# LSTM, windowed attention, deformable convolution and block transform on one core: the value sums of four heads in one product, eight steps per linear layer

## The chip, the cores and the metric

One Trainium2 chip, one core of it. The metric is the device time of one launch in microseconds, the median of the runs of a kernel. Engines: PE (TensorE, matmul), PEld (its weight loads), DVE (VectorE), ACT (ScalarE), POOL (GpSimd), SP (SyncE, here a queue of DMAs).

## What is computed

The input x is 4 images of 32 channels and 96 x 96 pixels in fp32. Four residual layers follow, each on the normalised x (mean and variance of one channel):

```python
x = x + _L0_conv_ref(_gn(x), ...)   # windows: 8x8 queries, 14x14 keys, 4 heads of 8 channels
x = x + _L1_conv_ref(_gn(x), ...)   # LSTM along the last axis, hidden 128, then a linear layer
x = x + _L2_conv_ref(_gn(x), ...)   # deformable 3x3 convolution: offsets, bilinear samples, product
x = x + _L3_conv_ref(_gn(x), M)     # 8x8 block transform on both sides
```

In the attention the scores of 64 queries against 196 keys go through a softmax and weight the values (`out = einsum('bij,bjd->bid', attn, v)`). The LSTM has 96 steps for 96 rows of each image, four gates of 128. The deformable layer samples nine taps of each pixel at four corners.

## The kernel before

The 128 partitions hold four strips of 24 image rows times 32 channels. Every engine has its own hand-written instruction stream, and semaphores alone tie them. The stages follow each other in all streams: attention of images 0 and 1, LSTM of the pair 0 and 1, `prepare(0)` (offsets and sample table), attention 2, `prepare(1)`, attention 3, LSTM of the pair 2 and 3, `prepare(2)`, block transforms of 0 and 1, `prepare(3)`, transforms of 2 and 3.

**Attention** of one image is a loop over 24 units `U` (a group `G` of a block row's half, a strip `b`), and three steps `s` in each, 72 steps. PE in a step: `fill` (scores of a unit ahead, for the row maxima), `turned_scores` (scores with keys on partitions, two blocks), `sums` of two blocks, and sometimes a projection. `sums` (line 1358) multiplies the exponentials `pt` with the values `v`: per block two chunks of 98 keys and four heads, eight fp32 products whose stationary side is 98 x 9 (8 values and a column of ones for the divisor), with 64 moving columns. Head `h` writes the partitions from 32h on of `pv_ps`. An fp32 product is two MATMUL and two LDWEIGHTS records in the trace, so a step has 32 of each. DVE copies the sums of a whole unit from PSUM once (`read_sums`, line 956), ACT computes the exponentials (line 648).

**LSTM** of a pair is a loop over 96 steps with one chain per image (`a`). After each four steps `linear` (line 1459) puts them through the linear layer, four products of 96 columns per image, and DVE adds the result (line 1080).

**Deformable layer.** `prepare` makes the table and, in `offsets` (line 1508), the offset convolution in three chunks `m` of two halves, 9 products of 384 columns each half; ACT reads them (line 750) and DVE computes indices and weights (`pixel_math`). The samples of an image are 72 sampling units. POOL issues nine gathers per unit (line 565) into a ring of six; DVE weighs and adds the corners (lines 854, 856, 859) and turns the result (line 863); PE convolves three units at a time (`convolve`, line 1262).

**What sets the order.** The sampling units are spread over the other stages: every stream calls `point()` at the same places (once per attention step, once per LSTM step, and so on), and `due_units()` is a hand-written table that says how many units DVE has done by which point; PE's convolutions follow two points later. POOL runs on its own, up to six units ahead of DVE's `reduced`.

```python
stages = ((2 * (6 + 3 * NU) + W + TABLE_POINTS + 3, 0),
          (6 + 3 * NU, 42), (TABLE_POINTS + 3, 52),
          (6 + 3 * NU, 93), (W, 128), (TABLE_POINTS + 3, 137), ...
```

So 42 units are done by the end of attention 2, 52 by the end of `prepare(1)`, 93 by the end of attention 3, 128 by the end of the second LSTM and 137 by the end of `prepare(2)`, of 288.

## Time and profile before

| | |
|---|---|
| median of 3 runs | 5245.94 us (5235.35 to 5256.99) |
| profiled execution | 5222.64 us |
| its span, first to last instruction | 5220.7 us |
| PE, PEld busy | 2376.3 us, 1928.8 us |
| DVE, ACT busy | 2133.6 us, 997.4 us |
| POOL busy | 2584.3 us |
| granted PE clock, mean | 0.641 |

No engine is busy for more than half of the span. The share of an engine is an average over stages that differ, so the stages have to be read one by one: the first gather is issued at 942.4 us, and from there on POOL's gathers run beside everything else.

### The profile page before, as it was taken

The numbers are of one execution on the slowest core, as the hardware profiler recorded it, in microseconds if no ns is written. First come the engines' busy times: TensorE is split into PE (matmuls) and PEld (weight loads), VectorE is DVE, ScalarE is ACT, GpSimd is POOL, SyncE is SP. The second block draws the span as 40 slices with busy tenths as digits, with TensorE's granted clock in tenths as the row PEclk, the third lists the DMA queues.
The fourth block names the chain that finished last, engine by engine and source line by source line (L and its number), as shares of the span: only waits on it lengthen the run. The fifth ranks groups of instructions, "written<-read, shape, count | busy, mean of one in ns | idle before, by whom it ended". The sixth has DMA issues, their size and how long they took to land.

```text
span 5220.7 us, 60707 instructions
## 1 busy us (share of the span) xinstructions
PE 2376.3 (46%) x23456; PEld 1928.8 (37%) x23456; DVE 2133.6 (41%) x4275; ACT 997.4 (19%) x2358; POOL 2584.3 (50%) x2615
## 2 busy tenths in 40 slices
PE   5878798555554454565576666123101200200102
PEld 4757687333433243443465664112101200100101
DVE  4757555444443544443444445314311421321322
ACT  3646444222211121221222222001000000000000
POOL 1000000455556645555444455666776677577574
PEclk9868899655665656555677677556555555555555
DMA  5545200333331233331221112113111111111121
GB/s 185 156 126 154 65 1 12 112 112 88 86 92 47 88 114 107 93 94 50 64 65 32 30 35 88 42 52 102 51 52 42 46 52 49 46 52 49 37 52 40
DMA packets 192004, 373.49 MB, mean 72 GB/s; under 512 B 58958, under 2 KB 88782, under 8 KB 191710
## 3 DMA queue, kind: packets, MB, share of 16 engines
q0 software_dynamic: 82944, 170.04, 12.5%
q1 hardware_dynamic: 106100, 197.38, 12.3%
q8 instruction: 186, 3.05, 0.2%
q10 hardware_dynamic: 2672, 2.18, 0.1%
q14 instruction: 102, 0.84, 0.1%
HBM read 264.18 MB, written 104.33 MB: 71 GB/s over the span
## 4 chain that ended last, share of the span: by engine, by line
another core or an unknown queue 28%; issue 20%; PE 19%; DVE 15%; POOL 9%; ACT 3%; DMA 1%; SPq 0%; DVEq 0%; ACTq 0%; POOLq 0%
POOL got L565 9%; PE gates L1450 4%; DVE got L854 3%; PE bank L1368 3%; DVE mx L935 2%; PE bank L1262 2%; DVE red L856 1%; PE gates L1339 1%; ACT sig L721 1%; DVE prod L1106 1%; DVE samp L859 1%; PE bank L1303 1%; PE gates L1353 1%; PE gates L1438 1%
## 5 line engine op out<-in xcount | busy, mean ns | idle before, releaser
L565 POOL DMA_INDIRECT got<-sample_table,index x2592 | 2570.7, 992 | 2561.3 <-DVE index L1191 904.7
L1262 PE MATMUL bank<-turned,wout 128*128 128x96 f32 x1728 | 346.7, 376 | 1356.2 <-issue 740.5
L1262 PEld LDWEIGHTS bank<-turned,wout 128*128 128x128 f32 x1728 | 324.7, 285 | 1378.6 <-issue 837.5
L854 DVE TENSOR_TENSOR got<-got,weight 128x1152 f32<-128x1152 f32 x288 | 387.7, 1346 | 453.0 <-DMA got<-sample_table,index 450.5
L1450 PE MATMUL gates<-hist,whh 128*128 128x96 f32 x3040 | 481.5, 309 | 185.9 <-DVE hist L1112 98.9
L1450 PEld LDWEIGHTS gates<-hist,whh 128*128 128x128 f32 x3040 | 433.2, 219 | 223.5 <-DVE hist L1112 124.7
L935 DVE TENSOR_REDUCE mx<-gates 128x2 f32<-128x392 f32 x576 | 298.4, 556 | 508.7 <-remote 279.3
L1368 PE MATMUL bank<-pt,v 98*9 98x64 f32 x9216 | 313.6, 263 | 270.6 <-issue 269.9
L863 DVE STREAM_TRANSPOSE turned<-samp 128x288 f32<-128x288 f32 x288 | 137.8, 478 | 710.2 <-remote 575.4
L648 ACT ACTIVATE pt<-gates 98x512 f32<-98x512 f32 x384 | 225.8, 596 | 710.6 <-remote 398.7
L1368 PEld LDWEIGHTS bank<-pt,v 98*9 98x9 f32 x9216 | 194.7, 106 | 373.3 <-issue 352.5
L1106 DVE TENSOR_TENSOR prod<-sig,gc 128x192 f32<-128x192 f32 x384 | 136.2, 355 | 347.8 <-ACT sig L721 247.5
L588 ACT ACTIVATE std<-bank,eps 128x1 f32<-128x1 f32 x16 | 4.2, 261 | 1350.2 <-PE bank L1252 792.5
L1339 PE MATMUL gates<-kst,qst 96*128 96x196 bf16 x1152 | 205.3, 306 | 77.0 <-DVE mx L935 47.8
L1438 PE MATMUL gates<-xs,wa 128*128 128x192 bf16 x768 | 211.9, 276 | 53.9 <-ACT sig L721 24.4
L856 DVE TENSOR_TENSOR red<-got 128x576 f32<-128x576 f32 x288 | 218.3, 758 | 9.9
L1440 PE MATMUL gates<-ones,bw 96*128 96x192 bf16 x768 | 211.9, 276 | 1.4 <-issue 1.4
L1439 PE MATMUL gates<-xs,wb 128*128 128x192 bf16 x768 | 210.4, 274 | 2.4 <-issue 2.4
L1353 PE MATMUL gates<-qst,kst 98*98 98x128 bf16 x1536 | 184.5, 263 | 54.2 <-issue 44.2
L1508 PE MATMUL bank<-near,cw 128*128 128x384 f32 x432 | 164.5, 530 | 62.4 <-issue 52.7
L956 DVE COPY osb<-bank 128x384 f32<-128x384 f32 x96 | 52.5, 546 | 308.8 <-remote 203.5
L1353 PEld LDWEIGHTS gates<-qst,kst 98*98 98x98 bf16 x1536 | 153.7, 161 | 67.0 <-issue 52.3
(131 smaller groups left out, 3355.7 us busy)
## 6 DMA issues: line engine op xcount, KB each, us to landing
kst<-k_parts SPq DMA_DIRECT2D x96, 441.0 KB
got<-sample_table,index POOLq DMA_INDIRECT x2592
qst<-q_parts SPq DMA_DIRECT2D x96, 288.0 KB
k_parts<-kp SPq DMA_DIRECT2D x24, 882.0 KB
k_parts<-kp SPq DMA_DIRECT2D x24, 588.0 KB
q_parts<-qp SPq DMA_DIRECT2D x24, 576.0 KB
sample_table<-tab SPq DMA_DIRECT2D x8, 1568.0 KB
q_parts<-qp SPq DMA_DIRECT2D x24, 384.0 KB
```

Source lines behind the costliest of these rows:

```text
L565: pool.indirect_dma_start(out=got[:, uu % RING, n, :], out_offset=None, in_=tables[p], in_offset=bass.IndirectOffsetOnAxis(ap=at, axis=0)) ...
L648: act.activation(pt[:, n % SLOTS].rearrange("p a c n -> p (a c n)"), st_ps[n % SLOTS][0:HKEYS, :], ACT.Exp).then_inc(exp_done, 1)
L854: dve.tensor_tensor(corners, corners, w, ALU.mult).then_inc(weighted, 1)
L856: dve.tensor_tensor(red[:, :, :], got[:, slot, :, 0:2 * C], got[:, slot, :, 2 * C:4 * C], ALU.add).then_inc(reduced, 1)
L935: dve.tensor_reduce(mx[:, U % 2, j // 3, 2 * (j % 3):2 * (j % 3) + 2], s_ps[j % 2][:, 0:2 * KEYS].rearrange("p (k n) -> p k n", n=KEYS), A ...
L1262: mm = pe.matmul(out_ps[n % 2][:, at:at + GN], wout[:, tap, :], turned[:, k % 2, tap, :], start=(tap == 0), stop=(tap == NTAP - 1))
L1339: mm = pe.matmul(s_ps[j % 2][:, KEYS * k:KEYS * (k + 1)], qst[0:ROWS, U % KR, j // 3, blk].rearrange("p s q -> p (s q)"), kst[0:ROWS, U % ...
L1353: mm = pe.matmul(st_ps[n % SLOTS][0:HKEYS, at:at + P], kst[0:ROWS + 2, U % KR, pair, blk, HKEYS * chunk:HKEYS * (chunk + 1)], qst[0:ROWS + ...
L1368: mm = pe.matmul(pv_ps[32 * h:32 * h + D + 1, QS * blk:QS * (blk + 1)], v[:, G % 2, 2 * blk + chunk, j, h, :], pt[:, n % SLOTS, h // 2, ch ...
L1438: pe.matmul(gate(a, n), wa[:, w], xin, start=(n % 2 == 0), stop=False, skip_group_check=True)
L1440: mm = pe.matmul(gate(a, n), bw[0:96, w], ones[0:96, :], start=False, stop=(first == 0), skip_group_check=True)
L1450: mm = pe.matmul(gate(a, n)[:, h:h + W], whh[:, w], hist[:, a, (t - 1) % HIST, :], start=False, stop=True, skip_group_check=True)
```

## The change

**Value sums.** The tile `v` is laid out anew: for each chunk of keys a row of 128 columns holds four heads at a stride of 32 (8 values and a one each, and other chunks' values in between), so that one product with a 98 x 128 stationary side and 256 moving columns gives the sums of all heads against the exponentials of all heads. A step has four products instead of 16 (8 MATMUL records instead of 32). Only the four diagonal blocks (32 partitions x 64 columns) are used. A step of two blocks fills the whole bank `pv_ps`, so it is read after every step: DVE copies heads 0 and 1 (`read_low`), ACT heads 2 and 3 (`read_high`), two copies each, and `sums` of the next step waits for both. `osb` gets a fifth slot. The fill with ones covers the whole of `v` (4160 elements a partition instead of 384).

**LSTM.** `linear` takes eight steps at a time (192 columns), `hist` holds sixteen. Code for one joint chain is added but both entries of `JOINT` are False, so it makes no instruction. `whh` and `wlin` are loaded by SP before each LSTM, after the attention's space is free, and `ones` is set by DVE.

**Offsets.** ACT may read the first half while PE computes the second; a point stands after each half, so `prepare` has 10 points instead of 7.

**The table.** 47 units by the end of attention 2 (42 before), 55 by the end of `prepare(1)` (52), 101 by the end of attention 3 (93), 130 by the end of the LSTM (128), 138 by the end of `prepare(2)` (137). By stage that is 47, 8, 46, 29, 8 and then 150 units, where it was 42, 10, 41, 35, 9 and 151.

PE in the first steps of an attention, before; `bank<-pt,v` are the value sums, counts are products:

```order
L1321 MATMUL bank<-strip,wq 128x64 x6
L1368 MATMUL bank<-pt,v 9x64 x16
L1339 MATMUL gates<-kst,qst 128x196 x4
L1353 MATMUL gates<-qst,kst 98x128 x4
L1353 MATMUL bank<-qst,kst 98x128 x4
L1368 MATMUL bank<-pt,v 9x64 x16
```

and now:

```order
L1400 MATMUL bank<-strip,wq 128x64 x6
L1453 MATMUL bank<-pt,v 128x256 x4
L1418 MATMUL gates<-kst,qst 128x196 x4
L1432 MATMUL gates<-qst,kst 98x128 x4
L1432 MATMUL bank<-qst,kst 98x128 x4
L1453 MATMUL bank<-pt,v 128x256 x4
```

The place of the sums is the same; their number falls to a quarter and their columns rise fourfold.

DVE around the end of the first unit, before (`osb<-bank` copies the sums, `mx` are row maxima, `mparts` the maxima's parts):

```order
L935 TENSOR_REDUCE mx<-gates 128x2 x6
L944 TENSOR_SCALAR mparts<-bank 12x128
L946 SCALAR_TENSOR_TENSOR mparts<-bank,mparts 12x128
L956 COPY osb<-bank 128x6x8x8
L901 TENSOR_SCALAR strip<-x,rstd,shift 128x14x51
L935 TENSOR_REDUCE mx<-gates 128x2 x2
```

and now:

```order
L1004 COPY osb<-bank 32x2x8x8
L1005 COPY osb<-bank 32x2x8x8
L985 TENSOR_REDUCE mx<-gates 128x2 x2
L1004 COPY osb<-bank 32x2x8x8
L1005 COPY osb<-bank 32x2x8x8
L985 TENSOR_REDUCE mx<-gates 128x2 x2
L994 TENSOR_SCALAR mparts<-bank 12x128
L996 SCALAR_TENSOR_TENSOR mparts<-bank,mparts 12x128
L951 TENSOR_SCALAR strip<-x,rstd,shift 128x14x51
L1004 COPY osb<-bank 32x2x8x8
L1005 COPY osb<-bank 32x2x8x8
```

One large copy at the end of a unit has become two small ones at the head of each step, behind whatever DVE did in the step before, sampling units included.

ACT, a few steps on, before (`pt` are the exponentials):

```order
L648 ACTIVATE pt<-gates 98x512
L648 ACTIVATE pt<-bank 98x512
L620 ACTIVATE qp<-q 128x768
L648 ACTIVATE pt<-gates 98x512 x2
```

and now:

```order
L675 ACTIVATE pt<-gates 98x512
L675 ACTIVATE pt<-bank 98x512
L683 ACTIVATE osb<-bank 32x2x8x8
L684 ACTIVATE osb<-bank 32x2x8x8
L646 ACTIVATE qp<-q 128x768
L675 ACTIVATE pt<-gates 98x512 x2
```

ACT reads the other two heads behind the two exponentials of a step.

The diff, without the code of the joint chain:

```diff
 SLOTS = 3
+OSLOTS = J + 1
+VROW = C * HEADS
+VTILES = NB * 2 * J // 3
...
 CHUNK = max(b - a for a, b in CHUNKS)
-LIN = 4
+LIN = 8
 GATE_I = 512 - 2 * W
-HIST = 8
+JOINT = (False, False)
+HIST = 16
...
-    stages = ((2 * (6 + 3 * NU) + W + TABLE_POINTS + 3, 0),
-              (6 + 3 * NU, 42), (TABLE_POINTS + 3, 52),
-              (6 + 3 * NU, 93), (W, 128), (TABLE_POINTS + 3, 137),
-              (REST[0], 137 + REST[0]), (NT + 1, 153), (NT + 1, 156), (TABLE_POINTS, 160), (1, 161), (REST[1], 161 + REST[1]), (1, 170),
-              (REST[2], 170 + REST[2]), (1, 196), (REST[3], 196 + REST[3]), (NT + 1, 230), (REST[4] - FLUSH, B * UNITS), (FLUSH, B * UNITS))
+    stages = ((2 * (6 + 3 * NU) + W + PREP_POINTS, 0),
+              (6 + 3 * NU, 47), (PREP_POINTS, 55),
+              (6 + 3 * NU, 101), (W, 130), (PREP_POINTS, 138),
+              (REST[0], 138 + REST[0]), (NT + 1, 153), (NT + 1, 156), (TABLE_POINTS, 160), (2, 162), (REST[1], 162 + REST[1]), (2, 171),
+              (REST[2], 171 + REST[2]), (2, 196), (REST[3], 196 + REST[3]), (NT + 1, 230), (REST[4] - FLUSH, B * UNITS), (FLUSH, B * UNITS))
...
 TABLE_POINTS = 4
+PREP_POINTS = TABLE_POINTS + 2 * NCH
 FLUSH = 8
-REST = (13, 8, 25, 30, 58 + FLUSH)
+REST = (13, 7, 23, 30, 58 + FLUSH)
...
             qst = sb("qst", [P, KR, 2, NB, 2, QS], BF16, where=a0)
-            v = sb("v", [HKEYS, 2, NB * 2, J, HEADS, D + 1], where=a0)
+            v = sb("v", [HKEYS, 2, VTILES * VROW + C], where=a0)
...
             mparts = sb("mparts", [2 * NB, 2, 2, P], BF16, where=a0)
-            osb = sb("osb", [P, J, BLOCK * NB * BLOCK], where=a0)
+            osb = sb("osb", [P, OSLOTS, BLOCK * NB * BLOCK], where=a0)
...
             hist = sb("hist", [HID, 2, HIST, W], where=a1)
+            ones = sb("ones", [96, 4 * W], BF16, where=a1)
+            whh = sb("whh", [HID, 4 * HID], where=a1)
+            wlin = sb("wlin", [HID, C], where=a1)
...
+        def sums_of(h):
+            return pv_ps[C * h:C * (h + 1), :].rearrange("p (k g i j) -> p k g i j", g=HEADS, i=BLOCK, j=BLOCK)[:, :, h]
+        def sums_to(UU, h, s):
+            return osb[C * h:C * (h + 1), UU % OSLOTS, :].rearrange("p (i k j) -> p k i j", i=BLOCK, j=BLOCK)[:, 2 * s:2 * s + 2]
+        def sums_slot_free(eng, p, U):
+            if U >= OSLOTS:
+                eng.wait_ge(misc_done, NM * p + MISC_NUMBER["o", (U - OSLOTS) // J, 1] + 1)
+            elif p > 0:
+                eng.wait_ge(misc_done, NM * (p - 1) + MISC_NUMBER["o", (NU + U - OSLOTS) // J, 1] + 1)
...
             def sequence_parts(pair):
+                sp.wait_ge(x_added, 4 * NG * (pair + 1))
+                for dst, src in ((whh[:, :], w_hh), (wlin[:, :], w_lin)):
+                    sp.dma_start(dst, src).then_inc(steps_in, 16)
...
                         act.wait_ge(pv_done, NB * (NU * p + J * (G - 1)))
-                    act.activation(v[:, G % 2, 4 * i:4 * i + 4, :, :, 0:D].rearrange("p t b h d -> p t (b h) d"),
-                                   misc_ps[0:HKEYS, :].rearrange("p (t m d) -> p t m d", t=4, d=D), ACT.Copy).then_inc(v_ready, 1)
+                    at = (D + 1) * i
+                    act.activation(v[:, G % 2, 0:VTILES * VROW].rearrange("p (m d) -> p m d", d=C)[:, :, at:at + D],
+                                   misc_ps[0:HKEYS, :].rearrange("p (m d) -> p m d", d=D), ACT.Copy).then_inc(v_ready, 1)
...
+                def read_high(U, s):
+                    UU = NU * p + U
+                    act.wait_ge(pv_done, NB * UU + 2 * s + 2)
+                    if s == 0:
+                        sums_slot_free(act, p, U)
+                    act.activation(sums_to(UU, 2, s), sums_of(2), ACT.Copy)
+                    act.activation(sums_to(UU, 3, s), sums_of(3), ACT.Copy).then_inc(high_read, 1)
...
                 if p != 1:
-                    act.activation(v[:, :, :, :, :, D:D + 1].rearrange("p l t b h d -> p (l t b h) d"),
-                                   ident[0:HKEYS, 0:1].unsqueeze(1).to_broadcast([HKEYS, 2 * NB * 2 * J * HEADS, 1]), ACT.Copy,
-                                   scale=0.0, bias=1.0).then_inc(ones_set, 1)
+                    act.activation(v[:, :, :].rearrange("p l n -> p (l n)"), ident[0:HKEYS, 0:1].to_broadcast([HKEYS, 2 * (VTILES * VROW + C)]),
+                                   ACT.Copy, scale=0.0, bias=1.0).then_inc(ones_set, 1)
...
                         exps(U, 2 * s + 1)
+                        if s > 0:
+                            read_high(U, s - 1)
+                        elif U > 0:
+                            read_high(U - 1, 2)
...
                                 cast_k(G + 2, 1)
+                read_high(NU - 1, 2)
...
                     h = W * (t % 2)
-                    for a in range(2):
...
                     n = NCH * p + m
-                    act.wait_ge(off_done, n + 1)
...
                     for half in range(2):
+                        act.wait_ge(off_done, 2 * n + half + 1)
...
-                def read_sums(U):
+                def read_low(U, s):
                     UU = NU * p + U
-                    dve.wait_ge(pv_done, NB * (UU + 1))
-                    if U >= J:
-                        dve.wait_ge(misc_done, NM * p + MISC_NUMBER["o", U // J - 1, 1] + 1)
-                    elif p > 0:
-                        dve.wait_ge(misc_done, NM * (p - 1) + MISC_NUMBER["o", NG - 1, 1] + 1)
-                    dve.tensor_copy(osb[:, U % J, :].rearrange("p (i k j) -> p k i j", i=BLOCK, j=BLOCK),
-                                    pv_ps[:, 0:NB * QS].rearrange("p (k i j) -> p k i j", i=BLOCK, j=BLOCK)).then_inc(pv_read, 1)
+                    dve.wait_ge(pv_done, NB * UU + 2 * s + 2)
+                    if s == 0:
+                        sums_slot_free(dve, p, U)
+                    dve.tensor_copy(sums_to(UU, 0, s), sums_of(0))
+                    dve.tensor_copy(sums_to(UU, 1, s), sums_of(1)).then_inc(low_read, 1)
...
                     for s in range(3):
+                        if s > 0:
+                            read_low(U, s - 1)
+                        elif U > 0:
+                            read_low(U - 1, 2)
...
                             split_max(U + 2)
-                    read_sums(U)
...
                         load_strip(G + 3)
+                read_low(NU - 1, 2)
...
                                              in1=cols, op0=ALU.add, op1=ALU.add).then_inc(lin_added[a], 1)
-                    if g % 4 == 3:
+                    if g % 2 == 1:
                         dve.wait_ge(lin_added[a], n + 1)
-                        k = g // 4
-                        record(p, 2, k, image(p)[:, :, 4 * LIN * k:4 * LIN * (k + 1)])
+                        k = g // 2
+                        record(p, 2, k, image(p)[:, :, 2 * LIN * k:2 * LIN * (k + 1)])
...
                     combine(2 * pair + a, 1, 6)
+                dve.memset(ones[:, :], 1.0).then_inc(bias_ones, 1)
...
                     tt = W * pair + t
-                    for a in range(2):
...
                 for m in range(NCH):
+                    point()
...
                     elif kind == "o":
-                        pe.wait_ge(pv_read, NU * p + J * (G + 1))
+                        pe.wait_ge(low_read, 3 * (NU * p + J * (G + 1)))
+                        pe.wait_ge(high_read, 3 * (NU * p + J * (G + 1)))
...
                                 mm = pe.matmul(misc_ps[C * j:C * (j + 1), N * k:N * (k + 1)], hrows[:, k, :],
-                                               osb[:, j, N * i:N * (i + 1)], start=True, stop=True)
+                                               osb[:, (NU * p + J * G + j) % OSLOTS, N * i:N * (i + 1)], start=True, stop=True)
...
-                def sums(U, blk):
+                def values(slot, t, j):
+                    at = VROW * (t % 4 * J + j) + (D + 1) * (t // 4)
+                    return v[:, slot, at:at + VROW]
+                def sums(U, s):
...
                     G, j = U // J, U % J
-                    n = NB * UU + blk
-                    if blk == 0:
+                    if s == 0:
                         pe.wait_ge(v_ready, 3 * (NG * p + G) + 3)
-                        wait(pe, pv_read, UU)
-                    pe.wait_ge(exp_done, n + 1)
-                    for chunk in range(2):
-                        for h in range(HEADS):
-                            mm = pe.matmul(pv_ps[32 * h:32 * h + D + 1, QS * blk:QS * (blk + 1)],
-                                           v[:, G % 2, 2 * blk + chunk, j, h, :],
-                                           pt[:, n % SLOTS, h // 2, chunk, QS * (h % 2):QS * (h % 2 + 1)],
-                                           start=(chunk == 0), stop=(chunk == 1))
-                    mm.then_inc(pv_done, 1)
+                    wait(pe, low_read, 3 * UU + s)
+                    wait(pe, high_read, 3 * UU + s)
+                    for k in range(2):
+                        n = NB * UU + 2 * s + k
+                        pe.wait_ge(exp_done, n + 1)
+                        for chunk in range(2):
+                            mm = pe.matmul(pv_ps[:, 2 * P * k:2 * P * (k + 1)], values(G % 2, 2 * (2 * s + k) + chunk, j),
+                                           pt[:, n % SLOTS, :, chunk, :], start=(chunk == 0), stop=(chunk == 1))
+                        mm.then_inc(pv_done, 1)
...
                         if s > 0:
-                            for k in range(2):
-                                sums(U, 2 * s + k)
+                            sums(U, s)
...
                         if s == 0:
-                            for k in range(2):
-                                sums(U, k)
+                            sums(U, 0)
...
+                pe.wait_ge(bias_ones, pair + 1)
+                pe.wait_ge(steps_in, 32 * (pair + 1))
...
                     n = NCH * p + m
-                    if m > 0:
-                        pe.wait_ge(off_out, 2 * n)
-                    else:
+                    if m == 0:
...
                     for half in range(2):
+                        wait(pe, off_out, 2 * (n - 1) + half + 1)
...
                                            near[:, top:top + MROWS // 2, tap % 3:tap % 3 + W], start=(tap == 0), stop=(tap == NTAP - 1))
-                    mm.then_inc(off_done, 1)
+                        mm.then_inc(off_done, 1)
+                        point()
...
                     offsets(m)
-                    point()
```

## Rows read from the trace of the kernel before

**Rows 1.** Busy time by stretch: attention 1, LSTM 0, attention 2, attention 3, LSTM 1.

```profile
core 0: us, PE busy (x) PEld busy (x) DVE busy (x) ACT busy (x) POOL busy (x), PEclk, DMA share, GB/s
287.80:543.20 255.40, 205.26 (x3676) 164.11 (x3676) 163.55 (x314) 136.70 (x249) 0.00 (x0) 0.76 0.48 143
543.20:905.90 362.70, 311.25 (x3064) 286.27 (x3064) 202.55 (x675) 170.97 (x597) 0.00 (x0) 0.97 0.09 24
973.20:1704.60 731.40, 358.50 (x3910) 262.71 (x3910) 291.23 (x494) 140.85 (x250) 403.63 (x409) 0.58 0.31 87
...
1829.80:2514.60 684.80, 375.03 (x3928) 276.88 (x3928) 290.98 (x495) 140.38 (x250) 366.63 (x374) 0.56 0.32 89
2514.60:3185.30 670.70, 454.06 (x3280) 406.31 (x3280) 308.42 (x826) 174.91 (x597) 307.05 (x318) 0.74 0.17 44
```

**Rows 2.** POOL in order of time, two gathers one after the other in attention 2.

```profile
1408.16 0.94 POOL L565 DMA_INDIRECT got<-sample_table,index  x1 [0.30 <-issue]
1409.41 0.94 POOL L565 DMA_INDIRECT got<-sample_table,index  x1 [0.30 <-issue]
```

**Rows 3.** Busy time in 4 us pieces of attention 2: a run of 18 gathers, then the pause.

```profile
1393.90:1397.90 4.00, 3.01 (x56) 1.75 (x48) 3.06 (x6) 1.99 (x4) 3.09 (x4) 0.92 0.82 218
...
1401.90:1405.90 4.00, 2.34 (x11) 1.19 (x11) 0.00 (x0) 0.52 (x1) 3.06 (x4) 0.50 0.21 55
...
1409.90:1413.90 4.00, 0.00 (x0) 0.00 (x0) 0.00 (x0) 0.00 (x0) 3.09 (x4) 0.50 0.22 57
...
1427.40:1431.40 4.00, 4.00 (x50) 3.44 (x49) 3.93 (x6) 1.93 (x3) 0.00 (x0) 0.50 0.51 146
```

**Rows 4.** Waits in attention 2: who waited for whom, us in total, times, longest.

```profile
ACT pt L648 <- remote: 276.3, 40, 24.6
POOL got L565 <- DVE red L856: 194.4, 30, 16.6
...
PE bank L1368 <- issue: 130.0, 122, 8.0
```

**Rows 5.** In order of time, near the end: PE's loads and products beside back-to-back gathers.

```profile
4041.84 0.29 PEld L1508 LDWEIGHTS bank<-near,cw 128*128 128x128 f32 x1 [2.51 <-issue]
4043.24 0.80 PE L1508 MATMUL bank<-near,cw 128*128 128x384 f32 x1 [2.00 <-issue]
4044.64 0.29 PEld L1508 LDWEIGHTS bank<-near,cw 128*128 128x128 f32 x1 [2.51 <-issue]
```

**Rows 6.** The value sums (line 1368) alone in attention 1 and in attention 2.

```profile
287.80:543.20 255.40, 52.75 (x2304) 38.21 (x2304) 0.76 0.48 143
973.20:1704.60 731.40, 99.42 (x2304) 57.24 (x2304) 0.58 0.31 87
```

**Rows 7.** PE in order of time, prepare 0: products of 384 columns without gathers beside them.

```profile
921.08 11.78 PE L1508 MATMUL bank<-near,cw 128*128 128x384 f32 x36
```

**Rows 8.** Groups by form: busy us, mean ns of one, idle before.

```profile
L956 DVE COPY osb<-bank 128x384 f32<-128x384 f32 x96 | 52.5, 546 | 308.8 <-remote 203.5 <-PE bank L1368 89.2 <-PE bank L1310 12.4
...
L829 DVE COPY mean<-bank 128x1 f32<-128x1 f32 x16 | 2.5, 158 | 39.7 <-PE bank L1250 24.1 <-issue 11.0 <-remote 4.6
...
L718 ACT ACTIVATE gc<-gates 128x96 f32<-128x96 f32 x384 | 92.4, 241 | 202.3 <-remote 158.7 <-PE gates L1450 38.9 <-issue 0.9
...
L648 ACT ACTIVATE pt<-gates 98x512 f32<-98x512 f32 x384 | 225.8, 596 | 710.6 <-remote 398.7 <-PE bank L1368 152.1 <-PE gates L1353 124.0
...
L653 ACT ACTIVATE v<-ident 98x384 f32<-98x384 f32 x3 | 2.7, 889 | 1.3 <-DVE shift L838 0.8 <-issue 0.4
...
L854 DVE TENSOR_TENSOR got<-got,weight 128x1152 f32<-128x1152 f32 x288 | 387.7, 1346 | 453.0 <-DMA got<-sample_table,index 450.5 <-remote 1.6 <-issue 0.5
...
L1459 PE MATMUL bank<-hist,wlin 128*32 128x96 f32 x768 | 43.2, 279 | 9.2 <-issue 6.5 <-DVE hist L1112 2.7
...
L1080 DVE SCALAR_TENSOR_TENSOR x<-bank,blin,x 128x96 f32<-128x96 f32 x96 | 26.6, 308 | 3.1 <-remote 3.1
...
L750 ACT ACTIVATE ot<-bank,obias 128x384 f32<-128x384 f32 x24 | 12.6, 576 | 628.0 <-PE bank L1508 470.1 <-remote 132.6 <-issue 25.3
```

124 lines of the change are left out of this document (104 added, 20 removed).

## The prediction

> **What bounds the kernel now.** I read the busy time by stretch first, cut where the normalisations stand, so that each attention and LSTM is a row of its own [rows 1]. Attention 1 and LSTM 0 have no gathers beside them: 255.4 us with PE busy for 205.3, and 362.7 us with PE busy for 311.3. The same stages with sampling units spread into them take 731.4, 684.8 and 670.7 us, and PE is busy for only half to two thirds of that. The excess by unit is (731.4 - 255.4)/42 = 11.3 us in attention 2, (684.8 - 255.4)/41 = 10.5 us in attention 3, and (670.7 - 362.7)/35 = 8.8 us in the LSTM. POOL issues a gather every 1.25 us [rows 2], so nine, a unit, take it 11.25 us. An attention thus hides almost nothing of a unit, though a unit asks DVE for only (291.2 - 163.6)/42 = 3.0 us [rows 1], of which the weighing takes 1.35 [rows 8].
>
> The 4 us pieces show why [rows 3]. At the start of a run of 18 gathers PE issues 48 loads in 4 us; 8 us on it is 11, 16 us on it is none, and DVE and ACT stand still with it; in the pause after the run it is 49 again. The waits of the stage say the same: the exponentials waited 276 us for something that no engine's own work explains, the value sums 130 us for nothing but their issue, and POOL 194 us for DVE [rows 4]. Near the end, beside back-to-back gathers, loads and products come strictly alternating, one each 1.4 us, though the product takes 0.80 and the load 0.29 [rows 5]. So beside a run of gathers PE first slows by the instruction, and it is the number of instructions, not their length, that seems to be rationed. From the first gather on, the span is POOL's running time plus the pauses in which it waits for DVE, which waits for PE. Before the first gather PE itself is the bound of the two attentions.
>
> **The value sums without gathers beside them.** Now 32 records a step, 2304 in 72 steps, take 52.75 us, 0.73 us a step [rows 6]. The new step has 8 records of 256 columns. Thirty-six records of 384 columns take 11.78 us [rows 7], 0.327 each, so 0.218 for 256 and 1.75 us a step: 1.01 us more, 73 us an attention. The trace shows that four heads now run side by side on PE's columns: 32 x 64 columns at the speed of rows 7 would take 1.75 us too, and they take 0.73, a factor of 2.4. The Trainium skill, TensorEngine Tiling (Array Packing), Theoretical Speedup, gives up to four times for 32 columns; giving up a full factor of four would add 3 x 52.75 = 158 us an attention. The measured factor of 2.4 decides. Against the 73 us: the rest of PE's work, 205.3 - 52.75 = 152.5 us, ran at a granted clock of 0.76, while the LSTM, with PE busy for 86%, had 0.97 [rows 1]. With longer products PE will be busy for over 80%; at 0.95 the rest shrinks to 122 us, and the sums come to 72 x 1.75/0.95 = 132. That leaves +49, of which PE's waits for DVE (50 us of idle) take a little: I take **+45 each, +90** for attentions 0 and 1. The ends are +20 and +113 (all at 0.76: 72 x (1.75/0.76 - 0.73)) each. The Trainium skill, TensorE: Matmul & The Clock Gate, Part 1, says that activity releases a throttled clock; the rows above agree.
>
> **The reads.** A copy of 128 elements on DVE lies between 158 ns for one and 546 for 384: 287 ns; six instead of one large one a unit add 1.18 us, 28 us an attention. On ACT, between 241 for 96 and 596 for 512, it is 268 ns, six a unit, 39 us an attention [rows 8]. Both lie beside PE: DVE comes to 192 and ACT to 176 of 300 us. They are taken at nothing there. The cover is PE; were it gone, the 28 us would show. The new wait of `sums` on both reads is a rival below. The fill with ones grows from 384 to 4160 elements, 3.7 us by the exponentials' rate against 0.89, three times and ahead of everything: **+8** (up to 26 at the fill's own rate). The loads of `whh` and `wlin` stand ahead of the part stores on SP but those wait for casts anyway: 0.
>
> **Attentions 2 and 3.** PE's loads fall from 3676 to 3676 - 2304 + 576 = 1948 an attention. By time of the undisturbed stage that is 14.4 a us before, 8.4 in the LSTM, and 6.5 now (1948 in 300). The two known points, 10.9 us a unit at 14.4 and 8.8 at 8.4, give 8.1 at 6.5 along a line. This is the step that carries the forecast, an estimate from two points; its ends are 11.25 (nothing hidden) and, if POOL never pauses, a stage as long as POOL's own time. With the undisturbed length of 255.4 + 45 = 300: attention 2 takes 300 + 47 x 8.1 = 681, **-51**; attention 3 takes 300 + 46 x 8.1 = 673, **-12**, each with five units more than before. The LSTM has six units fewer at 8.8: **-53**. The two prepare stages have three fewer and the rest one fewer, at POOL's 11.25: **-34** and **-11**.
>
> **Linear layer and offsets.** The records of line 1459 halve, but their columns double; 43.2 us of PE lose perhaps a quarter, and DVE's 96 adds of 308 ns become 48 of about 0.4 us, -10 us, some of it between steps of a chain [rows 8]: **-6**. ACT's read of a first half (0.58 us, 12 times) goes behind PE's second half: **-4**. The three extra points change only where units stand.
>
> **Sum:** 90 + 8 - 51 - 12 - 53 - 34 - 11 - 6 - 4 = -73 us. Against the profiled execution (5222.6 us, its span 5220.7) that is 5150. That execution lies 23 us under the median of the runs, so against the median of 5246 it is **5173 us**, 1.4% faster.
>
> **Rivals.**
> *The starvation goes by time, not by number* (slower). Speaking for it: 16 us into the run there were no loads at all [rows 3], so fewer instructions would not help there; and attention 2, with PE's columns fourfold at the low clock, has more to do in the pauses. It decides where a unit costs over 8.9 us (73/93 = 0.8 more than I take). At 10 us a unit it adds 93 x 1.9 = 177: 5350. At the full old prices with +73 in each attention, it is 5547. Against it: the LSTM, with fewer loads, does hide more.
> *A new wait takes the old one's place* (slower). `sums` waits for `read_low`, which stands behind the sampling units of the step before on DVE. 93 units of 3.04 us are 283 us; if half of it comes onto PE's path, +141: 5314. Against it: the row maxima stand ahead of the units, and PE has a step's scores to compute meanwhile.
> *Column packing is lost at its full factor* (slower): +113 in place of +45 for attentions 0 and 1, and as much again in 2 and 3: about 5440. Against it stands the 2.4 of rows 6 and 7.
> *POOL never pauses* (faster still). Then attention 2 takes 47 x 11.25 + 45 for its opening = 574 (-157) and attention 3 562 (-122): 90 + 8 - 157 - 122 - 108 = -289, 4957 us. For it: 1948 loads in 529 us are 3.7 a us, less than a run of gathers lets through in its first 8 us. Against it: later in a run it lets through less.
> *It cancels*: a unit at about 8.9 us, within 0.5% (about what a measurement of this kernel can tell from no change).
>
> **How the numbers follow.** Forecast 0.40, POOL without pauses 0.14, cancelled 0.11, starvation by time 0.20, new wait 0.12, packing 0.03. Faster by over 0.5%: 0.54; within: 0.11; slower: 0.35. The range leaves out the outer halves of the two extremes: 4990 to 5380. The forecast's own case spans 5090 to 5215.
>
> **What would show it.** Right: attention 1 near 300 us with a clock over 0.9; attention 2 and 3 at or under their old lengths with five units more each; LSTM 1 near 618 us; the waits for issue before the sums nearly gone; about 16160 matmul records instead of 23456. Wrong: a clock that stays at 0.76 and attention 1 at 330 us or more; PE waiting long for DVE's `osb` copies; POOL's waits for DVE in attention 2 as long as before.

## The result and the profile after

The changed kernel takes 5304.84 us (median of 4 runs, 5302.95 to 5318.85); the kernel before took 5240.65 us (4 runs) beside it. The ratio is 1.0109, 95% interval 1.0084 to 1.0133: **slower by 1.1%**, where I had forecast 1.4% faster. The profiled execution took 5318.85 us, its span 5316.8 us. The ratios below leave out executions that ran longer than their fellows at a lower clock; one profile shown below, that of four short products, is of such an execution (6188 us, where its two fast ones took 6058 and 6099).

The busy time by stretch of the changed kernel, cut at the normalisations as in [rows 1] (stretch, its length, busy us and instructions of PE, PEld, DVE, ACT and POOL, granted clock, DMA share, GB/s): attention 0, attention 1, LSTM 0, attention 2, prepare 1, attention 3, LSTM 1, prepare 2, the rest.

```profile
8.46:338.90 330.44, 267.68 (x1948) 224.78 (x1948) 198.55 (x440) 184.49 (x395) 13.11 (x17) 0.99 0.41 126
338.90:646.90 308.00, 267.58 (x1948) 224.56 (x1948) 193.03 (x434) 179.67 (x393) 0.00 (x0) 0.88 0.39 118
646.90:1008.50 361.60, 306.45 (x2872) 282.71 (x2872) 200.77 (x653) 172.60 (x597) 0.00 (x0) 0.96 0.09 25
1072.80:1840.80 768.00, 429.48 (x2218) 338.64 (x2218) 337.02 (x636) 183.72 (x394) 448.57 (x456) 0.64 0.31 86
1840.80:1955.20 114.40, 66.49 (x220) 43.43 (x220) 66.20 (x129) 18.17 (x31) 62.12 (x60) 0.69 0.31 92
1955.20:2688.50 733.30, 400.79 (x2218) 320.04 (x2218) 334.81 (x635) 184.52 (x394) 422.87 (x424) 0.67 0.31 88
2688.50:3294.10 605.60, 421.83 (x3052) 381.60 (x3052) 287.18 (x778) 172.29 (x597) 245.69 (x256) 0.78 0.16 43
3294.10:3569.50 275.40, 68.42 (x274) 49.73 (x274) 102.98 (x177) 18.06 (x31) 200.84 (x197) 0.59 0.25 71
3569.50:5316.80 1747.30, 294.34 (x1244) 248.96 (x1244) 481.80 (x731) 41.54 (x71) 1173.18 (x1179) 0.53 0.19 51
```

Against [rows 1] the two attentions without gathers rose by 51 and 53 us, as forecast (53 with the fill, 45), and LSTM 1 fell by 65 (forecast 53). The two attentions with gathers, where the gain should have come from, **rose** by 37 and 49 us (forecast -51 and -12): POOL still issues for only 449 us of 768. The price of a unit by the prediction's own formula is (768.0 - 308.0)/47 = 9.8 us and (733.3 - 308.0)/46 = 9.2, not 8.1.

The value sums alone in attentions 1 and 2 of the changed kernel (PE and PEld only), then the costliest forms of attention 1 that bear on them (busy us, mean ns of one, idle before):

```profile
338.90:646.90 308.00, 145.15 (x576) 107.12 (x576) 0.88 0.39 118
1072.80:1840.80 768.00, 210.56 (x576) 146.49 (x576) 0.64 0.31 86
```

```profile
L1453 PE MATMUL bank<-pt,v 98*128 98x256 f32 x576 | 145.1, 396 | 7.2 <-DVE osb L1005 6.5 <-issue 0.5
L1453 PEld LDWEIGHTS bank<-pt,v 98*128 98x128 f32 x576 | 107.1, 195 | 22.2 <-DVE osb L1005 5.4 <-issue 3.9
...
L1432 PEld LDWEIGHTS gates<-qst,kst 98*98 98x98 bf16 x384 | 29.2, 128 | 3.0 <-DMA qst<-mparts 2.5
L1418 PEld LDWEIGHTS gates<-kst,qst 96*128 96x128 bf16 x288 | 26.2, 102 | 22.7 <-DVE mx L985 11.6 <-issue 5.0
```

The sums take 145 us where 52.75 stood [rows 6], at a clock of 0.88; the forecast was 132 at 0.95.

Waits in attention 2 of the changed kernel, beside [rows 4] (who waited for whom, us in total, times, longest):

```profile
ACT pt L675 <- remote: 217.5, 30, 19.9
POOL got L591 <- DVE red L906: 185.0, 41, 15.4
DVE osb L1004 <- remote: 144.5, 19, 24.5
...
PEld bank L1453 <- DVE osb L1005: 81.8, 17, 27.3
PE bank L1453 <- DVE osb L1005: 58.5, 17, 15.4
...
PE bank L1453 <- issue: 39.8, 15, 9.6
```

The sums' waits for issue fell from 130 to 40 us, as forecast. But POOL waits for DVE nearly as long as before (185 and 194 us), the exponentials still wait 218 us for something that no engine's work explains, and the sums now wait for DVE's reads. That POOL's waits stay is the mark that the prediction named for "wrong". The profile writes "remote" where it finds no work that ended shortly before the wait did.

What such a stretch is made of shows in order of time: attention 3 of the changed kernel, in a run of 36 gathers (start us, us, engine, line, operation, count, idle before and for whom).

```profile
2139.22 0.51 PE L1418 MATMUL gates<-kst,qst 96*128 96x196 bf16 x4
...
2139.57 0.61 PE L1432 MATMUL gates<-qst,kst 98*98 98x128 bf16 x8
...
2140.02 0.28 PE L1408 MATMUL bank<-ident,mx 128*12 128x128 f32 x1
...
2150.23 0.57 DVE L985 TENSOR_REDUCE mx<-gates 128x2 f32<-128x392 f32 x1 [13.20 <-remote]
...
2161.49 0.60 ACT L675 ACTIVATE pt<-gates 98x512 f32<-98x512 f32 x1 [21.41 <-remote]
...
2167.32 0.94 POOL L591 DMA_INDIRECT got<-sample_table,index  x1 [0.31 <-issue]
2171.29 0.28 DVE L994 TENSOR_SCALAR mparts<-bank 12x128 bf16<-12x128 f32 x1 [14.59 <-remote]
...
2171.94 1.51 PE L1389 MATMUL bank<-osb,hrows 128*32 128x192 f32 x16 [29.13 <-DVE mparts L996]
```

In these rows, in which the ends of products are modelled, PE had filled the scores by 2139.7, but the row maxima that wait for them start at 2150.2. It had made the turned scores by 2140.2; the exponentials start at 2161.5. It had turned the maxima at 2140.3; DVE reads them at 2171.3, three microseconds after the last gather, and PE, which needs that bank, stood for 29 us. Between 2143 and 2171 PE issues nothing at all. So deep in a run it is not that PE's instructions are slow: **what PE has finished, by the trace, reaches the engines that wait for it ten to thirty microseconds late**.

The packed trace also records the updates of the semaphores (some are missing), and they show where the delay lies. The signal for the row maxima is recorded at 2150.21, for the exponentials at 2161.47, for the turned maxima at 2171.27, each 0.02 us before the engine starts that waits for it, and they come in the order in which PE made them. So it is the signal that comes late, and no engine is slow to act on it. I set every recorded update against the last end of an instruction that makes it. In attention 1 none of PE's 512 is over 1.5 us late. In attention 2 of the changed kernel 184 of 467 are, by up to 26 us, and in attention 3 197 of 479, by up to 31. Those of DVE, ACT and POOL are never over 0.2 us late in any of these stages: only PE's results are held back. In the LSTM 1, with its short runs of gathers, 123 of PE's 372 are late, by 7.4 us at most. Whether the products themselves end late or only their signals, modelled ends can't tell.

### The profile page after: what moved, and what is told of

It reads as the page before. It is cut to its first block, busy times and chain, and to the rows that moved or that the text cites. A ratio compares the mean times of both kernels' runs of the same rounds, so it can differ in the third digit from the quotient of the medians.

```text
span 5316.8 us, 47505 instructions
## 1 busy us (share of the span) xinstructions
PE 2568.2 (48%) x16160; PEld 2143.3 (40%) x16160; DVE 2247.5 (42%) x4708; ACT 1173.1 (22%) x2934; POOL 2588.4 (49%) x2614
## 4 chain that ended last, share of the span: by engine, by line
another core or an unknown queue 36%; PE 19%; DVE 16%; issue 10%; POOL 7%; ACT 4%; DMA 0%; SPq 0%; DVEq 0%; ACTq 0%; POOLq 0%
POOL got L591 7%; PE bank L1453 6%; PE gates L1531 4%; DVE got L904 3%; DVE mx L985 2%; DVE red L906 2%; ACT sig L771 1%; DVE prod L1179 1%; PE bank L1642 1%; DVE samp L909 1%; PE bank L1340 1%; DVE gc L1183 1%; PE gates L1418 1%; PE bank L1395 1%
## 5 line engine op out<-in xcount | busy, mean ns | idle before, releaser
L1340 PE MATMUL bank<-turned,wout 128*128 128x96 f32 x1728 | 325.4, 367 | 1353.7 <-issue 586.8
L1453 PE MATMUL bank<-pt,v 98*128 98x256 f32 x2304 | 703.4, 457 | 214.8 <-DVE osb L1005 112.0
L1453 PEld LDWEIGHTS bank<-pt,v 98*128 98x128 f32 x2304 | 502.3, 228 | 315.8 <-DVE osb L1005 128.4
L1531 PE MATMUL gates<-hist,whh 128*128 128x96 f32 x3040 | 465.0, 304 | 169.8 <-DVE hist L1185 125.3
L1531 PEld LDWEIGHTS gates<-hist,whh 128*128 128x128 f32 x3040 | 419.9, 214 | 207.5 <-DVE hist L1185 151.4
L1004 DVE COPY osb<-bank 32x128 f32<-32x128 f32 x288 | 78.4, 272 | 501.7 <-remote 272.5
L1418 PE MATMUL gates<-kst,qst 96*128 96x196 bf16 x1152 | 180.8, 281 | 97.6 <-DVE mx L985 61.5
L1432 PE MATMUL gates<-qst,kst 98*98 98x128 bf16 x1536 | 160.4, 239 | 71.0 <-issue 52.3
L774 ACT ACTIVATE tcell<-gc 128x96 f32<-128x96 f32 x384 | 108.6, 283 | 354.9 <-DVE gc L1183 314.2
```

Of the source, the lines that this page charges most:

```text
L1340: mm = pe.matmul(out_ps[n % 2][:, at:at + GN], wout[:, tap, :], turned[:, k % 2, tap, :], start=(tap == 0), stop=(tap == NTAP - 1))
L1418: mm = pe.matmul(s_ps[j % 2][:, KEYS * k:KEYS * (k + 1)], qst[0:ROWS, U % KR, j // 3, blk].rearrange("p s q -> p (s q)"), kst[0:ROWS, U % ...
L1453: mm = pe.matmul(pv_ps[:, 2 * P * k:2 * P * (k + 1)], values(G % 2, 2 * (2 * s + k) + chunk, j), pt[:, n % SLOTS, :, chunk, :], start=(chu ...
L1531: mm = pe.matmul(gate(a, n)[:, h:h + W], whh[:, w], hist[:, a, (t - 1) % HIST, :], start=False, stop=True, skip_group_check=True)
```

## The experiments

Each ratio is against the kernel before on the same chip. Runs of one group ran on one chip. Where a stage is compared across groups, note how far the same program differs: an attention without gathers by some 5 us (255.4 to 260.5), one with gathers by up to 49 (shown below).

### The parts of the change, one at a time

The value sums alone (the change with the other parts undone):

```diff
-LIN = 8
-HIST = 16
+LIN = 4
+HIST = 8
...
-              (6 + 3 * NU, 47), (PREP_POINTS, 55),
-              (6 + 3 * NU, 101), (W, 130), (PREP_POINTS, 138),
+              (6 + 3 * NU, 42), (PREP_POINTS, 52),
+              (6 + 3 * NU, 93), (W, 128), (PREP_POINTS, 137),
...
-                        mm.then_inc(off_done, 1)
-                        point()
+                    mm.then_inc(off_done, 1)
```

> The kernel before with only the value sums in one product (with what goes with them: the reads on two engines, the moved weights and ones); old unit table, LIN 4, old offsets. Theory 'sums': the longer products cost the two attentions without gathers what the changed kernel showed, +51 and +53 us, and a sampling unit in attentions 2 and 3 costs about 9.8 and 9.2 us, so attention 2 with 42 units takes 308 + 42 x 9.8 = 720 (-11) and attention 3 with 41 units 308 + 41 x 9.2 = 685 (0): about +95 us in all, 5340 us, slower than the whole change. Theory 'table': the sums come out even or better (my forecast's price of 8.1 us a unit holds as long as an attention has 42 units: 648 and 640 us for attentions 2 and 3, -83 and -45), and it is the five more units in each that overload an attention: about -30 us, 5215 us.

Measured 1.0106 (1.0086 to 1.0126). Then the changed kernel with only the table's lines of this diff undone:

> The changed kernel with the unit table of before (42, 52, 93, 128, 137 units due at the stages' ends, 35 in LSTM 1 in place of 29). Theory 'sums': nearly as slow as the whole change, within 15 us of it (5290 to 5320), since a unit costs 9.8 and 9.2 us in the attentions, 8.4 in the LSTM and up to 11.3 in the other stages: attentions 2 and 3 shorter by 5 units each (-49, -46), LSTM 1 longer by 6 (+50), prepare and rest by 4 (+45). Theory 'table': 60 us or more faster than the whole change, 5245 us or below.

Measured 1.0099 (1.0080 to 1.0117). The kernel before with only the new table, and with only `LIN = 8` and `HIST = 16`:

> The kernel before with only the new unit table. At the old prices (11.3, 10.5, 8.8 us a unit in attentions 2, 3 and LSTM 1, 11.25 elsewhere): +56 +53 -53 -34 -11 = +11 us, 5252 us. Theory 'table' says +60 us or more.

> The kernel before with only 8 steps per linear layer (and 16 steps of history). By the prediction's term -6 us; a rival: the longer adds of DVE and products of PE stand in the two chains of the LSTM and cost as much as the halved number saves, 0. Either way within 15 us of the kernel before.

Measured 1.0045 (1.0022 to 1.0069) and 0.9988 (0.9968 to 1.0007). Later, in another group, the offsets in halves alone:

> The kernel before with only the offset products released by halves and the three extra points in each prepare stage; as many units a stage as before. By the prediction's term -4 us; within 15 us of the kernel before either way.

Measured 1.0023 (1.0009 to 1.0036), +12 us where -4 was forecast. So the value sums by themselves cost as much as the whole change; the rest comes to about nothing with them. Attentions 2 and 3 by stretch, first with `LIN` 8 alone (old sums), then with the sums alone, both at 42 and 41 units:

```profile
984.00:1733.90 749.90, 378.57 (x3910) 273.66 (x3910) 292.32 (x495) 140.07 (x250) 402.47 (x408) 0.55 0.29 85
1871.60:2566.40 694.80, 370.06 (x3928) 274.66 (x3928) 291.03 (x494) 140.79 (x250) 365.88 (x376) 0.57 0.30 88
```

```profile
1079.20:1799.50 720.30, 393.75 (x2182) 316.65 (x2182) 322.61 (x615) 184.83 (x394) 387.75 (x398) 0.67 0.30 87
1951.30:2625.80 674.50, 403.35 (x2200) 322.89 (x2200) 320.30 (x614) 184.16 (x394) 357.96 (x366) 0.68 0.31 89
```

1728 fewer products buy 30 and 20 us there. The changed kernel with the old table has the same new sums and the same units in these stages and took 732.0 and 685.4 us in the same group: by that run the gain is 18 and 9. It is small and not far above the scatter of a stage. The theory 'sums' had said 720 and 685; the theory 'table' 648 and 640, and it falls. The new table alone costs 0.45% (about 24 us; by the old prices it should have been 11).

### What the sums cost: products, weights, reads

In attentions 0 and 1 by head again, elsewhere as changed; then two heads a product everywhere:

```diff
+                        heads = 1 if p < 2 else 4
                         for chunk in range(2):
-                            mm = pe.matmul(pv_ps[:, 2 * P * k:2 * P * (k + 1)], values(G % 2, 2 * (2 * s + k) + chunk, j),
...
+                            for h in range(0, HEADS, heads):
+                                at = 2 * P * k + QS * h
+                                mm = pe.matmul(pv_ps[C * h:C * (h + heads), at:at + QS * heads],
...
```

> The changed kernel, but in attentions 0 and 1 (no gathers beside them) the sums are made by head again, four products of 32 weight columns and 64 moved ones side by side; reads, table, everything else as changed. Theory 'columns' (the +51 and +53 us of attentions 0 and 1 are the longer products): both return to 280 and 257 us, so 100 us less than the changed kernel, about 5205 us or 0.993 of the kernel before: it beats both. Theory 'wait' (the new reads and the wait for them are the loss): attention 1 stays at 290 us or more and the time at 0.999 or above.

Measured 0.9977 (0.9961 to 0.9993): faster than the kernel before, by a hair. With `heads = 2` for all:

> The changed kernel with two products of two heads each (64 weight columns, 128 moved) in place of one of four, in all attentions: 16 records a step, between 8 and 32. Theory 'columns': two products side by side take about 1.1 us a step in place of 1.75, attention 1 about 275 us. With a unit price between the changed kernel's and the old one, attentions 2 and 3 are 275 + 47 x 10.3 = 759 and 275 + 46 x 9.8 = 726: in all some 82 us less than the changed kernel, 0.996 of the kernel before. If records alone set the price of a unit, attentions 2 and 3 are longer than in the changed kernel; if PE's time does, they fall by 30 us or more each.

Measured 1.0120 (1.0098 to 1.0142), where 0.996 was expected: attentions 2 and 3 took 771.4 and 761.8 us, 6 and 24 more than with heads apart early in the same group (765.8 and 737.7). Same columns, but cut in four products over all 128 weight columns:

```diff
-                        for chunk in range(2):
-                            mm = pe.matmul(pv_ps[:, 2 * P * k:2 * P * (k + 1)], values(G % 2, 2 * (2 * s + k) + chunk, j),
...
+                        for h in range(HEADS):
+                            for chunk in range(2):
+                                at = 2 * P * k + QS * h
+                                mm = pe.matmul(pv_ps[:, at:at + QS], values(G % 2, 2 * (2 * s + k) + chunk, j),
...
```

> The changed kernel with each product of 256 moved columns cut into four of 64 over the same 128 weight columns (nothing side by side): the columns of the change, 32 records a step as before it. Theory 'number' (a gather run rations PE's instructions): attention 1 at 308 us or a little more, attentions 2 and 3 back at the old price of a unit, 308 + 47 x 11.3 = 839 and 308 + 46 x 10.5 = 791 us, 1.035 of the kernel before. Theory 'time' (a unit costs what PE's columns cost): attentions 2 and 3 within 20 us of 768 and 733.

Measured 1.1556 (1.1521 to 1.1592). And a quarter of the columns; this kernel leaves out the sums of three heads:

```diff
-            return pv_ps[C * h:C * (h + 1), :].rearrange("p (k g i j) -> p k g i j", g=HEADS, i=BLOCK, j=BLOCK)[:, :, h]
+            return pv_ps[C * h:C * (h + 1), :].rearrange("p (k g i j) -> p k g i j", g=HEADS, i=BLOCK, j=BLOCK)[:, :, 0]
...
-                            mm = pe.matmul(pv_ps[:, 2 * P * k:2 * P * (k + 1)], values(G % 2, 2 * (2 * s + k) + chunk, j),
-                                           pt[:, n % SLOTS, :, chunk, :], start=(chunk == 0), stop=(chunk == 1))
+                            mm = pe.matmul(pv_ps[:, 2 * P * k:2 * P * k + QS], values(G % 2, 2 * (2 * s + k) + chunk, j),
+                                           pt[:, n % SLOTS, 0, chunk, 0:QS], start=(chunk == 0), stop=(chunk == 1))
```

> The changed kernel with only the first head's 64 of the 256 columns moved in each product (three heads' sums are left out and the first one's are read in their place): the number of records of the change, a quarter of the columns. Attention 1 falls from 308 to about 245 us in either theory. Theory 'number': a unit costs as in the changed kernel, 9.8 and 9.2 us, attentions 2 and 3 at 245 + 47 x 9.8 = 706 and 245 + 46 x 9.2 = 668, in all some 255 us less than the changed kernel. Theory 'time': the price of a unit falls too, by a fifth (the share that the sums' three quarters have of PE's columns), 47 x 2 more in each: attentions 2 and 3 at 615 and 580.

Measured 1.0052 (1.0036 to 1.0069). The value sums in attention 1 by form, of the four in this order:

```profile
L1456 PE MATMUL bank<-pt,v 98*32 98x64 f32 x2304 | 54.9, 245 | 13.8 <-DVE osb L1005 7.6 <-issue 4.9 <-ACT osb L684 1.3
L1456 PEld LDWEIGHTS bank<-pt,v 98*32 98x32 f32 x2304 | 42.3, 124 | 25.2 <-issue 11.9 <-DVE osb L1005 9.3
```

```profile
L1456 PE MATMUL bank<-pt,v 98*64 98x128 f32 x1152 | 89.8, 304 | 11.7 <-DVE osb L1005 10.1 <-issue 0.8 <-ACT osb L684 0.2
L1456 PEld LDWEIGHTS bank<-pt,v 98*64 98x64 f32 x1152 | 71.1, 152 | 22.5 <-issue 11.5 <-DVE osb L1005 7.2
```

```profile
L1455 PE MATMUL bank<-pt,v 98*128 98x64 f32 x2304 | 401.0, 356 | 0.7 <-DVE osb L1005 0.7
L1455 PEld LDWEIGHTS bank<-pt,v 98*128 98x128 f32 x2304 | 397.6, 271 | 1.5 <-DVE osb L1005 0.9 <-issue 0.3
```

```profile
L1453 PE MATMUL bank<-pt,v 98*128 98x64 f32 x576 | 97.7, 327 | 10.7 <-DVE osb L1005 8.7 <-issue 1.1 <-ACT osb L684 0.3
L1453 PEld LDWEIGHTS bank<-pt,v 98*128 98x128 f32 x576 | 92.9, 243 | 14.1 <-DVE osb L1005 10.5 <-issue 3.1
```

Attention 1 took 271.4, 286.8, 601.5 and 297.3 us, at granted clocks of 0.78, 0.81, 0.62 and 0.71. By head it is 16 us over [rows 1] though PE's busy time is almost the same (207.5 and 205.3 us): that is the reads and the waits on both sides of them, which I had put at nothing. From there to 308 the product costs 37.

A quarter of the moved columns takes only 11 us off, for two reasons. The load of 128 weight columns remains, 93 us of loads for 98 of products. And the clock fell from 0.88 to 0.71, so that the rest of PE's work took 150.0 us (247.8 busy less 97.7) in place of 122.4. With four short products each has such a load, 0.17 us a record, and the attention doubles.

Taken at one clock, PE full speed alone, the starts of successive records of the sums in attention 1 lie 14 ns apart on average by head, 224 with 256 moved columns, 112 with 64 moved columns over 128 weight columns, and 111 in the four short products (gaps over 0.6 us left out). So four heads side by side (4 x 14 = 56 ns) are four times as fast as one product for all, and with 64 moved columns over 128 weight columns the weight load and not the columns sets the time. By an estimate from these figures that ends near 128 moved columns, where the columns alone would take the 112 ns too.

By the Trainium skill, TensorE: Matmul & The Clock Gate, LDWEIGHTS (loading the stationary operand), a load takes its columns divided by 1.2 in ns, 107 for 128 and 82 for 98. The bf16 row of 128 columns in attention 1 of the changed kernel (102) agrees; its bf16 row of 98 columns (128) and its fp32 row of 128 (195) do not.

Beside gathers these edits change little. The rows are attentions 2 and 3 with heads apart early (so with the changed sums there) and with a quarter of the columns, both at 47 and 46 units:

```profile
1008.30:1774.10 765.80, 410.67 (x2218) 324.21 (x2218) 336.72 (x637) 184.00 (x394) 443.07 (x456) 0.66 0.30 86
1888.50:2626.20 737.70, 389.24 (x2218) 313.90 (x2218) 334.86 (x635) 184.75 (x394) 424.52 (x426) 0.67 0.30 87
```

```profile
1051.80:1800.30 748.50, 389.08 (x2218) 344.47 (x2218) 336.20 (x637) 184.08 (x394) 448.24 (x455) 0.54 0.31 88
1914.70:2652.50 737.80, 376.51 (x2218) 336.27 (x2218) 334.48 (x634) 184.59 (x394) 421.40 (x426) 0.55 0.30 87
```

The expected lengths, 615 and 580 us by 'time', 706 and 668 by 'number', were both missed, but in part through the attention's own time, 297.3 us where both had 245. With it a unit costs (748.5 - 297.3)/47 = 9.6 us and (737.8 - 297.3)/46 = 9.6, as in the changed kernel (9.8 and 9.2): 'time' fails, 'number' does not. Four short products gave 903 and 874 us, where 'number' said 839 and 791 and 'time' about 768 and 733; with the 601 us of its own work a unit cost only (902.8 - 601.5)/47 = 6.4 us, with the old number of products. That speaks against 'number', though an attention so long has more room to hide units. The fills below settle it.

### The reads' wait

All reads on ScalarE, VectorE reads none:

```diff
-                    act.activation(sums_to(UU, 2, s), sums_of(2), ACT.Copy)
+                    for h in range(3):
+                        act.activation(sums_to(UU, h, s), sums_of(h), ACT.Copy)
...
-                            read_low(U, s - 1)
...
-                    wait(pe, low_read, 3 * UU + s)
```

> The changed kernel with all four heads' sums read by ScalarE; VectorE reads none. Theory 'wait' (the sums wait for reads that stand behind sampling units on VectorE): attentions 2 and 3 shorter by 30 us or more each. Theory 'no wait': ScalarE does 78 us more an attention, of which it has room for in attentions 2 and 3 (184 of 768 us busy) but less in 0 and 1 (180 of 308): attentions 0 and 1 a little longer (0 to +25 us each), 2 and 3 within 15 us.

Measured 1.0203 (1.0158 to 1.0248): all four attentions longer, 321.4, 785.5 and 752.6 us for the last three. With VectorE out of the sums' wait nothing is won. But the wait did not go, it moved: PE's products now waited for ScalarE's reads, in attention 2 nearly as long as for VectorE's before (58.5 us).

```profile
PE bank L1447 <- ACT osb L685: 43.9, 16, 14.1
```

So the run shows that VectorE's place in that wait is not the loss; what the wait as such costs it does not show.

### The length of a run of gathers

What the timeline showed, tested by work that is only added: one-element fills on POOL after a unit's nine gathers, so that no run is longer than nine.

```diff
                             in_offset=bass.IndirectOffsetOnAxis(ap=at, axis=0)).then_inc(gathered[uu % RING], 16)
+                    if uu < 104:
+                        for i in range(20):
+                            pool.memset(rest_of[:, :], 0.0).then_inc(padded, 1)
+                            pads += 1
+                            pool.wait_ge(padded, pads)
```

In the changed kernel, in the kernel before, and in the changed kernel with heads apart early:

> The changed kernel with a pause of POOL after the nine gathers of each of the first 104 units (those of attentions 2 and 3 and a few more): 20 one-element fills of a scratch tile, each waited for, some 3 us by the 0.1 us that such a fill takes. It only adds work. Theory 'long runs' (PE comes to a stand 8 us and more into a run of back-to-back gathers and is itself again 3 us after it, so it is the length of a run that matters): attentions 2 and 3 near POOL's own 47 x (11.25 + 3) = 670 us and 655, from 768 and 733, in all some 150 us less than the changed kernel, 0.98 of the kernel before. Theory 'gathers' (each gather costs PE the same wherever it stands): the pauses are lost or at best hidden in POOL's waits for DVE, 0 to +200 us, 1.01 to 1.05.

> The same pauses in the kernel before. By 'long runs' attentions 2 and 3 (42 and 41 units) go from 731 and 685 us to near 42 x 14.25 = 600 and 585, some 200 us less in all, 0.96; by 'gathers' no gain or up to 200 us more, 1.00 to 1.04.

> Sums by head in attentions 0 and 1, in one product in 2 and 3, and the pauses: the two edits add up if 'long runs' holds, 66 us (attentions 0 and 1, as measured) and 150 us less than the changed kernel, about 0.97 of the kernel before. By 'gathers' it is no better than 0.998.

Measured 0.9955 (0.9937 to 0.9973), 0.9719 (0.9680 to 0.9758) and 0.9867 (0.9829 to 0.9906). Attentions 2 and 3 took 697 and 707 us in the first and 628 and 635 in the second. **More work on POOL, and both kernels become faster**: the theory 'gathers' (each costs the same wherever it stands) falls. All three gain less than I expected (0.98, 0.96 and 0.97). For the changed kernel its waits in attention 2 suggest why:

```profile
PE bank L1461 <- DVE osb L1013: 138.2, 27, 10.1
DVE got L912 <- DMA got<-sample_table,index: 118.6, 19, 11.3
PEld bank L1461 <- DVE osb L1013: 113.2, 24, 10.4
```

POOL is now the late one. DVE waits for a unit's gathers, and behind that wait stand the reads on which the sums wait: the rival "a new wait" of the prediction, which shows once POOL no longer runs ahead. No run took this wait away by itself.

With 10 fills and with 5 in the kernel before, and 10 with the new sums in attentions 2 and 3 alone:

> The kernel before with 10 fills (1.6 us of fills; the gap between two units' gathers about 2.3 us) in place of 20 (3.9 us) after each of the first 104 units. With 20, POOL has become the bound of attentions 2 and 3 (15.1 us a unit, no wait for VectorE left). If PE recovers in 2.3 us too, a unit takes 13.4 us: attentions 2 and 3 at about 560 and 560 us (628 and 635 with 20 fills), about 0.95 of the kernel before. If 2.3 us are too short for PE to come back, runs count as long again: 0.98 to 1.00.

> The kernel before with 5 fills (a gap of about 1.5 us). A third point on the same curve: if a gap of any length resets the run, about 530 us an attention and 0.935; if the gap must let PE's backlog through, slower than with 10 fills, 0.97 to 1.00.

> The kernel before with the new value sums in attentions 2 and 3 alone (by head in 0 and 1, with the new reads), old table, old LIN and offsets, and 10 fills. Beside the run with 10 fills alone it prices the one-product sums once the runs of gathers are short. If fewer records still help beside gathers, attentions 2 and 3 are shorter than there by 20 us or more each; if POOL bounds both, they are equal and the whole is 35 us slower through attentions 0 and 1 (22 and 16 us each for the reads). If the wait of the sums on reads behind sampling units on VectorE (250 us of PE's waits in attention 2 with 20 fills) decides, attentions 2 and 3 are 30 us or more longer.

Measured 0.9562 (0.9533 to 0.9591), 0.9736 (0.9713 to 0.9758) and 0.9557 (0.9538 to 0.9577). With 10 fills in the kernel before, POOL in order of time, then the stretches of attention 2, attention 3 and LSTM 1, and waits in attention 2:

```profile
1313.73 0.94 POOL L568 DMA_INDIRECT got<-sample_table,index  x1 [0.30 <-issue]
1314.98 0.95 POOL L568 DMA_INDIRECT got<-sample_table,index  x1 [0.31 <-issue]
1315.92 1.52 POOL L573 MEMSET rest_of<- 128x1 f32 x10
1318.25 0.94 POOL L568 DMA_INDIRECT got<-sample_table,index  x1 [0.81 <-issue]
```

```profile
982.90:1553.90 571.00, 357.11 (x3910) 265.52 (x3910) 293.35 (x494) 139.67 (x250) 418.64 (x766) 0.59 0.36 106
1690.10:2298.00 607.90, 372.41 (x3928) 277.88 (x3928) 291.85 (x494) 139.98 (x250) 442.43 (x835) 0.58 0.35 103
2301.00:2968.60 667.60, 443.86 (x3276) 397.50 (x3276) 307.29 (x821) 174.91 (x596) 326.70 (x409) 0.76 0.16 46
```

```profile
ACT pt L656 <- remote: 200.6, 44, 9.8
POOL got L568 <- issue: 113.1, 343, 0.8
...
POOL got L568 <- POOL rest_of L573: 18.6, 23, 0.8
```

Every instruction of [rows 1]'s attention 2 is still there (3910 loads), and it takes 571 us in place of 731; POOL's 194 us of waiting for DVE [rows 4] are gone. With 259.6 us for this run's attention 1 a unit costs (571.0 - 259.6)/42 = 7.4 us, less than in the LSTM, with the most instructions of all. It is not a lower mean rate of gathers that helps here: POOL issued 366 in 571 us, 0.64 a us, against 409 in 731, 0.56. And the late results are not gone, they are less late: the exponentials still wait 200.6 us in 44 waits, but 9.8 us at most, where [rows 4] has 276.3 us in 40 waits and 24.6 at most. Of PE's semaphore updates 197 of 486 are over 1.5 us late, by 10.4 at most; in the kernel before 174 of 486, by up to 32. In attention 3 608 us stand against 560 expected. A gap of 2.3 us gave the best of the three; with 1.5 us it took 634 and 658 us, with 3.9 us POOL's own time became the bound. With the new sums in 2 and 3 and 10 fills these took 570.5 and 576.5 us: 0 and 31 us less than by head, and attentions 0 and 1 give back 36 for the reads. The two kernels are equal.

At last the whole changed kernel with 10 fills, and the kernel before with 10 fills in LSTM 1 too (`uu < 139`):

> The whole changed kernel with 10 fills after each of the first 104 units. If POOL bounds attentions 2 and 3 at 13.6 us a unit (571 us for 42 in the kernel before with 10 fills), they take 47 x 13.6 = 640 and 46 x 13.6 = 626 us, 235 us less than without fills, and the kernel 0.965 of the kernel before: still about 0.9% behind the kernel before with 10 fills (0.956), for attentions 0 and 1. If the reads' wait holds PE up (250 us of PE's waits with 20 fills), attentions 2 and 3 stay at 690 us or more and the whole at 0.985 or above.

> The kernel before with 10 fills after each of the first 139 units: those of LSTM 1 and its neighbours too. If the length of a run is what costs, LSTM 1, whose runs were mostly of nine gathers, stays at 668 us within 10 and the whole at 0.956; if a lower mean rate of gathers is what helps, LSTM 1 becomes 30 us or more shorter.

Measured 0.9706 (0.9663 to 0.9749) and 0.9470 (0.9427 to 0.9514). The changed kernel took 638.9 us in attention 2, against 640 expected, but 649.0 in attention 3 (626), and stays behind the kernel before with 10 fills: 0.9706 against 0.9562 on another chip, and 0.9470 on the same one with the fills in LSTM 1 too. LSTM 1 took 657.5 us, 10 less than with fills up to unit 104: at the edge of what I had set for either theory, so whether the fills help there too stays open. Attention 2 is the same program in both of these runs of the kernel before, yet took 571 us on one chip and 620 on the other; a difference of such stages between groups means little below that.

**The best of all**, two kernels that compute all of the reference: the kernel before with 10 fills after each unit, 4.4% faster (5.3% with them in LSTM 1 too, measured on another chip). It beats both kernels of this case. With the new sums in attentions 2 and 3 it is the same (0.9557).

## Why the prediction was wrong

- **The step that failed** is "The two known points, 10.9 us a unit at 14.4 and 8.8 at 8.4, give 8.1 at 6.5 along a line". Measured 9.8 and 9.2: 47 x 1.7 + 46 x 1.1 = 130 us, with an undisturbed attention of 308 us in place of 300 another 16. That is most of the 169 us from -73 to the +96 by which the two spans differ. The line was drawn through two *kinds of stage*, and it took their loads a microsecond for the cause of their difference. The LSTM has fewer loads, but its units also come singly: LSTM 1 of the changed kernel has 28 whole runs, all of nine gathers, while attention 2 has runs of 9 to 32 and attention 3 of up to 36. The fills show the length of a run to be a cause large enough: they change no PE instruction and bring a unit to 7.4 us. They do not show that it explains all of the difference between the two kinds of stage.
- **The reading of rows 3** ("8 us on it is 11, 16 us on it is none") was right, and the conclusion ("it is the number of instructions, not their length, that seems to be rationed") was half the truth: neither counts for much. Once PE's results arrive late, the engines wait for them, whatever they have to do. The number is not without effect: 1728 products fewer gave 30 and 20 us, or 18 and 9 by the second run.
- **Attentions 0 and 1**: +45 each forecast, +51 (with the fill) and +53 measured; the clock rose from 0.76 to 0.88 only. The price of the product was right: 0.218 us a record was forecast and 145.15/576 = 0.252 measured at a clock of 0.88, 0.222 at full speed; the rest of PE's work came to 122.4 us, forecast 122. The reads were put at nothing and cost 16 us; that the total was near the forecast all the same is in part luck, for the product then costs 37 and not 45. The factor of 2.4 was misread: it set rows 6, at a clock of 0.76, against rows 7, which ran at 1.00. At one clock it is four (above). The sum did not use it.
- **LSTM 1** -65 for -53. **Prepare 1, prepare 2 and the rest** -24 together (-11, +42 and -55) for -34 - 11 - 4: alone, the offsets in halves cost 12 us instead of saving 4. **Linear layer** -6, measured -6, with 0 inside its interval.
- **The rivals.** "The starvation goes by time, not by number" had set 8.9 us a unit as the point from which it decides, and it did; its time of 5350 was for 10 us. Its cause did not hold (a quarter of the columns changes nothing in attention 3). "A new wait": the wait is there, 58.5 us of PE's in attention 2 and more once POOL is the bound, but the units' price is explained without it; its share was not measured. "Column packing lost" had the factor of four right, but not the time: the clock rose in attention 1 from 0.76 to 0.88, and the stage grew by 53 us and not by 113. "POOL never pauses" was the forecast of another change: the fills make it nearly true.

What stays open is by what path a run of gathers holds back PE's completions. That they come late, and that the last of those held back came 3 to 5 us after the run's end (recorded at 2171.27 to 2172.78, the last gather ends at 2168.26), is what the trace shows; no run here separated the possible ways, nor the pause from whatever else the fills do.

## What to carry to other kernels

When an engine issues many small gathers beside a chain of other engines, look at the length of its unbroken runs before you count anybody's instructions, and try a short pause after each group: it is a loop of a few lines, and here it was worth 4.4% where a rewrite of the most numerous products lost 1.1%. Don't draw a price through two stages that differ in more than the quantity on the axis. And when four small products side by side become one, compare prices at one granted clock, and price the reads of the result and, where few columns move, the weight load of the large product.

## What the runs showed of the hardware

- Beside back-to-back indirect DMAs of GpSimd (one each 1.25 us) the signals of PE's finished work come late, up to 31 us in a run of 36; those of the other engines do not (within 0.2 us). The last ones came 3 to 5 us after the run. In runs of nine the delay was 7.4 us at most in the LSTM, and 10.4 in an attention with gaps of 2.3 us between them.
- An fp32 weight load took 124 ns for 32 columns (at a granted clock of 0.78), 152 for 64 (0.81) and 195 for 128 (0.88; 243 at 0.71, 271 at 0.62); in bf16 102 for 128 and 128 for 98 (both at 0.88).
- Four fp32 products over 32 weight columns each with 64 moved ones, side by side, start 14 ns apart at the full clock; products over 128 weight columns with the same 64 moved ones 111 ns apart, and with 256 moved ones 224. By busy time it is 24 ns (54.9 us for 2304, clock 0.78) against 174 (401.0 us for 2304, clock 0.62).
